# Graph network stack: the key and query weight products in two blocks, with the first state's transposes between them

**Trace summary.** How to read it: one execution, slowest core, us unless ns; L and a number is a source line. 1 busy time by engine, 2 the same in 40 slices (tenths; PEclk the granted TensorE clock), 3 DMA queues, 4 the chain that set the end, 5 groups by cost and what they waited for, 6 DMA issues and landing times.

```text
span 246.0 us, 5689 instructions; the slowest of 8 cores (243.9 to 246.0 us)
## 1 busy us (share of the span) xinstructions
PE 233.2 (95%) x1689; PEld 160.1 (65%) x1689; DVE 215.4 (88%) x734; ACT 202.8 (82%) x546; POOL 128.7 (52%) x149
## 2 busy tenths in 40 slices
PE   7699868999999999999999999999999999999993
PEld 3597346885879697797698575565465555645571
DVE  2366999999999999899997889799979899788995
ACT  4538999999999999999996786988869876966870
POOL 4145499578699888753746557262111502063063
PEclk9859999999999999999999999999999999999999
DMA  4895000000000000000000000000000000000014
GB/s 133 210 235 143 3 0 3 1 1 4 0 4 0 3 3 0 0 3 1 4 0 3 0 1 3 0 3 1 0 3 1 3 0 0 3 0 1 3 43 129
DMA packets 9951, 5.82 MB, mean 24 GB/s; under 512 B 321, under 2 KB 9793, under 8 KB 9922
## 3 DMA queue, kind: packets, MB, share of 16 engines
q1 hardware_dynamic: 7794, 4.42, 7.1%
q10 hardware_dynamic: 2128, 1.05, 1.5%
HBM read 4.42 MB, written 1.05 MB: 22 GB/s over the span
## 4 chain that ended last, share of the span: by engine, by line
PE 82%; DVE 8%; ACT 4%; issue 3%; POOL 1%; DVEq 0%; ACTq 0%; POOLq 0%
PE banks L512 14%; PE banks L514 14%; PE banks L513 14%; PE banks L656 12%; PE banks L645 5%; PE banks L764 3%; PE banks L751 3%; PE banks L524 2%; DVE logit L1328 2%; PE banks L624 2%; PE banks L698 2%; PE banks L533 1%; PE banks L709 1%; PE banks L544 1%; PE banks L588 1%
## 5 line engine op out<-in xcount | busy, mean ns | idle before, releaser
L919 ACT ACTIVATE prob<-prob,negmax 128x128 f32<-128x128 f32 x128 | 49.8, 405 | 0.1
L1134 POOL TENSOR_TENSOR prob<-prob,rowinv 128x512 f32<-128x512 f32 x30 | 34.0, 1152 | 10.2 <-DVE rowinv L1352 10.0
L656 PE MATMUL banks<-u_t,probT 128*128 128x128 f32 x256 | 31.3, 277 | 0.0
L656 PEld LDWEIGHTS banks<-u_t,probT 128*128 128x128 f32 x256 | 30.1, 192 | 1.3 <-DVE probT L1358 0.2
L1328 DVE CUSTOM_DVE_ANT_0 logit<-banks,l_mask_t 128x128 f32<-128x128 f32 x128 | 28.0, 284 | 1.0 <-PE banks L624 1.0
L1182 POOL TENSOR_TENSOR hs_lo<-hs,hs_hi 128x512 f16<-128x512 f32 x10 | 12.5, 1251 | 30.0 <-DVE hs_hi L1506 12.0
L919 ACT ACTIVATION_READ_ACCUMULATOR prob<-prob,negmax 128x1 f32 x128 | 26.1, 204 | 0.0
L512 PE MATMUL banks<-agg_hi_t,wih_hi 128*128 128x512 f16 (+1 forms) x63 | 23.2, 369 | 0.4 <-DVE agg_lo_t L1445 0.4
L512 PE MATMUL banks<-hs_hi,whh_hi 128*128 128x512 f16 (+1 forms) x63 | 23.2, 369 | 0.1
L514 PE MATMUL banks<-hs_hi,whh_lo 128*128 128x512 f16 (+1 forms) x63 | 23.2, 369 | 0.0
L514 PE MATMUL banks<-agg_hi_t,wih_lo 128*128 128x512 f16 (+1 forms) x63 | 23.2, 369 | 0.0
(11 more groups left out here) (215 smaller groups left out, 676.2 us busy)
## 6 DMA issues: line engine op xcount, KB each, us to landing
xw<-in_x SPq DMA_DIRECT2D x4, 256.0 KB, 7.0
adj_in<-in_adj SPq DMA_DIRECT2D x4, 256.0 KB, 7.5
out<-xw ACTq DMA_DIRECT2D x3, 256.0 KB, 2.4
weight_sb<-in_weight SPq DMA_DIRECT2D x1, 589.5 KB, 8.0
fc_sb<-in_fc SPq DMA_DIRECT2D x2, 256.0 KB, 6.0
fc_sb<-in_fc SPq DMA_DIRECT2D x1, 512.0 KB, 8.0
gru_sb<-in_gru SPq DMA_DIRECT2D x1, 512.0 KB, 9.8
out<-xw ACTq DMA_DIRECT2D x2, 128.0 KB, 2.3
```

What stands on the lines that cost most here:

```text
L656: last = mm(bank_of(st)[:, 0:D], probT[:, b % RPT, cols(h)], u_t[:, b % RU, cols(h)], start=(h == 0), stop=(h == HEADS - 1))
L919: a.activation(prob[:, b % RP, cols(h)], prob[:, b % RP, cols(h)], ACT.Exp, scale=sign, bias=negmax[:, b % RP, h:h + 1], accum_out=rowsum[ ...
L1134: p.tensor_tensor(four(prob[:, b % RP, c]), four(prob[:, b % RP, c]), rowinv[:, b % RP, 4 * half:4 * half + 4].unsqueeze(2) .broadcast_to( ...
```

**Starting point.**

| what | value |
|---|---|
| time, median of three | 248.61 us |
| the profiled execution's own time | 248.04 us |
| its span on core 7, the slowest | 246.0 us |
| spans of cores 0 to 7 | 245.7, 244.6, 244.0, 244.0, 244.0, 245.8, 243.9, 246.0 us |
| busy share: TensorE, VectorE, ScalarE, GpSimd | 95%, 88%, 82%, 52% |
| granted TensorE clock (PEclk), first five slices of 6.15 us, in tenths | 9, 8, 5, 9, 9 |

**Task.**

```python
h = jnp.maximum(_layernorm(x, axis=-1), 0.0)
feat_proj = (feats @ fc_w + fc_b).reshape(bs, n, HEADS, dim).transpose(0, 2, 1, 3)
q = feat_proj @ q_w + q_b
k = feat_proj @ k_w + k_b
logits = q + jnp.swapaxes(k, -1, -2)
masked = logits + (1.0 - adj_mat[:, None]) * NEG
masked = jax.nn.leaky_relu(masked, negative_slope=0.01)
attn = jax.nn.softmax(masked, axis=-1)
out = attn @ feat_proj
...
out = out @ fp_w + fp_b + feats
return jax.nn.sigmoid(out)
```

**Modification.** PQ becomes two steps. PQ:0 (heads 0 to 3) stands ahead of the transposes HT:0,0 and waits for the first weight load; PQ:1 (heads 4 to 7) stays after PB and waits for the second. Both write the same bank, and each signals once, so that ScalarE waits for the second signal before it reads. No matmul is added or dropped.

```diff
 ORDER = {
     "tensor": """
-        PH:0@0 PH:1@1 PH:2@0 HT:0,0@1 PB@0 PQ@2 PG:0@3 PG:1@4 KQ:0@2 ...
+        PH:0@0 PH:1@1 PH:2@0 PQ:0@2 HT:0,0@1 PB@0 PQ:1 PG:0@3 PG:1@4 KQ:0@2 ...
...
-            "PQ": lambda: [(wkq_lo_ready, 1)],
+            "PQ": lambda half: [(wkq_lo_ready, 1)] if half == 0 else [],
...
                     elif kind == "PQ":
+                        half = st[1]
                         pe.wait_ge(*first_loaded.at(0))
-                        pe.wait_ge(*fc_loaded[0].at(0))
-                        for free in bank_free(st):
-                            pe.wait_ge(*free)
-                        for h in range(HEADS):
-                            if h == HEADS // 2:
-                                pe.wait_ge(*fc_loaded[1].at(0))
-                            last = mm(bank_of(st)[:, 2 * h:2 * h + 2], fcwT_sb[:, h, :], qkw_sb, start=True, stop=True)
+                        pe.wait_ge(*fc_loaded[half].at(0))
+                        if half == 0:
+                            for free in bank_free(st):
+                                pe.wait_ge(*free)
+                        for h in range(4 * half, 4 * half + 4):
+                            last = mm(bank_of(("PQ", 0))[:, 2 * h:2 * h + 2], fcwT_sb[:, h, :], qkw_sb,
+                                      start=True, stop=True)
                         last.then_inc(wkq_product.sem, 1)
...
-                        act.wait_ge(*wkq_product.at(0))
-                        q, k = q_and_k(bank_of(st))
+                        act.wait_ge(*wkq_product.at(1))
+                        q, k = q_and_k(bank_of(("PQ", 0)))
```

More of the change, by code:

```diff
@@ L111 @@
     "tensor": """
-        PH:0@0 PH:1@1 PH:2@0 HT:0,0@1 PB@0 PQ@2 PG:0@3 PG:1@4 KQ:0@2 PO@5 U:0@4,2 S:0@0,1 HT:0,1@3 PS@4 S:1@6,7 PW:0@2
+        PH:0@0 PH:1@1 PH:2@0 PQ:0@2 HT:0,0@1 PB@0 PQ:1 PG:0@3 PG:1@4 KQ:0@2 PO@5 U:0@4,2 S:0@0,1 HT:0,1@3 PS@4 S:1@6,7 PW:0@2
         PW:1@5 PW:2@0 U:1@1,6 U:2@7,1 S:2@6,7 S:3@2,3 KQ:1@4 ADJ:0@6 HT:0,2@7 U:3@2,3 PW:3@1 PT:0@6,4 KQ:2@7 S:4@5,6
```

**Effect.** The edit hardly moved the run time (-0.44%).

The changed kernel takes 247.18 us (median of six, 246.61 to 247.63) against 248.27 us before (median of six, 247.69 to 248.68). The ratio is 0.9956 with a 95% interval of 0.9938 to 0.9974: faster by 0.4%, about 1.1 us. The experiments ran in two later sets, in which the cores ended less evenly, and their ratios leave disturbed executions out; so ratios are compared there, and spans only within one set of runs, unless the text says otherwise.

What follows compares the result with a forecast made beforehand. TensorE's queue was taken to bound the start; half the products leaving the path gives 1.7 us on the slowest cores, 0.9 on quick ones. It counted 1.9: 248.6 - 1.9 = 246.7 us, 8 in 10 between 245.2 and 248.3.

Steps and rivals of the forecast that it cites:

- a shorter stretch of TensorE ahead of G: TensorE's queue before G: the products' length is path, and four of the eight heads move ahead of the transposes.
- The term for the quick cores: Products at full clock: half of 1.95 us leaves the path, 0.9 us, of which G's load may take back 0.3.
- G's own weight load: G needs the third weight load, put at about 11.7 us; it hardly binds, taking back perhaps 0.3 us on quick cores.
- The moved block itself: Four heads ahead of the transposes, about 0.9 us at full clock, fit mostly into TensorE's idle time before 9.41 us.
- the start reaches the end one for one: From start to kernel end: core 7's products take 1.45 us longer than core 4's, it starts 0.4 later, ends 2.0 later.
- the 1.7 us for the slowest cores: Products ahead of G at a clock near 0.5 take 3.40 us; half leaves the path, 1.7 us.
- the strongest way to the other side: Clock drop shifts over G and KQ products on all cores, or one core stays half-clocked 2 us longer: 249.3 us; slower 0.11.
- up to 1.5 us on G from less idle time: G on a slow core: less idle time may keep full clock longer, up to another 1.5 us; it may equally not.

**Why the prediction was right in its direction and range, and too high in its size.**

The prediction was 246.7 us, 1.9 us less than 248.61; the measured gain was 1.1 us (ratio 0.9956, 0.9938 to 0.9974).

**The main cause was named rightly: a shorter stretch of TensorE ahead of G.** G is the product of the heads' weights with those of the output, and the first keys and queries stand behind it in TensorE's queue. Four of the eight heads' key and query weight products leave that stretch. With those four heads left out altogether and nothing put ahead of the transposes, the kernel took 0.9946 (0.9921 to 0.9971) of the time before; with the idle time filled by the same four heads and all eight computed again in their old place, 1.0009 (0.9981 to 1.0036). The shorter stretch alone gives the whole gain, the filling alone none.

**The term for the quick cores held.** It said that half of 1.95 us, some 0.9 us, leaves the path, and that G's own weight load may take back 0.3. In the profiles the median start of G over the eight cores went from 12.4 us (between 12.37 and 12.46) to 11.7 us (between 11.61 and 11.87), and two cores waited 0.37 and 0.71 us for that load. The moved block itself fitted only mostly into the idle time, as forecast: where the first weight load came late it pushed the transposes, to 9.68 and 9.61 us on two cores, against 9.01 on the earliest.

**From the first logit on, the start reaches the end one for one.** (The logits are the sums of the first keys and queries, the first result that the whole start leads to.) The span minus the start of the first logit on VectorE is 222.5 us on core 7 before (246.0 - 23.50), and 222.3 and 222.4 us on cores 2 and 3 after (242.2 - 19.87, 245.5 - 23.11), though these two lie 3.3 us apart at the end. From G's start it does not, as the next step shows.

**The mis-sized step was the 1.7 us for the slowest cores.** The prediction took the slowest cores to be those that run the products at half clock (3.40 us), and let half of that reach the end. (The other 0.2 us of its 1.9 have no term of their own.) Three things came in its place.

- On low-clocked cores the half clock now covers the first keys and queries too. TensorE on core 3 of a repeated run of the changed kernel (mean clock 0.982, span 246.0 us), and below it the last row for core 7 before (the two are from different sets of runs; columns: start and duration in us, engine, line; L544 are the products, L533 is G, L512 begins the first keys and queries, and L568, L567 before, is the step behind them):

```profile
11.46 1.51 PE L544 MATMUL banks<-first_sb,fc_sb 128*128 128x2 f32 x8
12.84 3.76 PE L533 MATMUL banks<-fc_sb 128*128 128x128 f32 x16
16.39 0.63 PE L512 MATMUL banks<-hT_hi,wq_hi 128*128 128x512 f16 x1
...
18.84 2.00 PE L568 MATMUL banks<-fc_sb,fcb_rep 128*128 128x128 f32 x16
```

```profile
19.09 2.00 PE L567 MATMUL banks<-fc_sb,fcb_rep 128*128 128x128 f32 x16
```

From the start of the products to G it is 1.38 us (12.84 - 11.46), against 3.26 before (14.10 - 10.84): the 1.7 us are won there, 1.88 in fact. But the first keys and queries take 2.45 us (18.84 - 16.39), against 1.43 (19.09 - 17.66): from 18.0 to 18.5 us this core has a clock of 0.50, where core 7 before had 1.00 again. That gives back 1.02 us. The transposes also started 0.63 us later (10.04 against 9.41), after 1.41 us of idle time, so not for the moved block. What is left at the first logit is 0.25 us (23.25 against 23.50). Four more cores that lost the clock ahead of G show the same, with 2.04 to 2.55 us for the keys and queries in the traces of three variants with the short stretch, against 1.47 and 1.55 on the other two slow cores before. With the idle time filled and the stretch long, two cores had 2.15 and 2.27 us as well, so it goes with the place of the half-clock time rather than with the short stretch alone. No run isolates it. It is part of what the prediction named as the strongest way to the other side, a drop that covers G and the keys and queries, though only on some cores.
- Cores with a low mean clock (below 0.987) did not vanish, and the time of such a core fell little: a median span of 245.9 us against 246.0 before in the repeated run, 245.3 against 246.0 with the wait named below removed, 245.4 against 245.9 with the four heads left out. What fell is their number: 19 of 88 cores (22%) of the repeated run against 76 of 176 (43%) beside them. One is enough to set the time of an execution.
- The slowest core changes its kind. In 6 of 17 executions of the changed kernel it was one whose mean clock was 0.987 or higher, against 2 of 22 and 6 of 34 in the two sets of the kernel before. In the first profile of the changed kernel, core 3 has the full clock and ends at 245.5 us, because VectorE waited 1.77 us for the third group's input load with the low part of G behind it in its queue; core 0, the slowest at 245.6 us, waited 1.34 us for it. Before the change the same wait was seen as well (1.28 us on core 5), but there TensorE's long block covered most of it: the keys and queries started only at 17.29 us, and the first logit came no later than on the slow cores without the wait (23.25 us against 23.34 and 23.50). With the wait removed and its work left in place, the slowest core was a low-clocked one in all 12 executions. The ratio then fell by only a further 0.0017, inside the uncertainty of 0.0025, so the loss to this wait is seen but not sized.

On the quickest cores TensorE is no longer what the first keys and queries wait for. On core 2 it was idle for 0.54 us until VectorE had the low part of the query weights, on core 3 for 0.92 us.

**The clock's part was left open, and it came with the short stretch more than with the filled idle time.** The prediction allowed up to 1.5 us on G from less idle time. G took 2.02 or 2.03 us on three cores after the change, against 2.96 to 3.76 on the eight cores before. But with the idle time filled and the stretch long, no core of 88 had a mean clock of 0.995 or more, against 25 of 272 before; with the stretch short and nothing put into the idle time, 14 of 96 had, and only 20 of 96 were below 0.987, against 121 of 272 before. So fewer cores had a low clock when the stretch of narrow products ahead of G was short, with the idle time filled or not. These products were four columns wide where nothing filled the idle time and two wide elsewhere; whether their number, their width or the earlier start of G matters was not separated. Nor is the idle time cleared of a part: the three slow cores before, which were at half clock by 11.5 us, had idled 1.79 to 1.98 us ahead of the transposes, the other five 0.53 to 1.05.

The two levels, full and half, are those that the Trainium skill names as 2.4 and 1.2 GHz ("TensorE: Matmul & The Clock Gate", "What's actually happening"). It also says there that the watching of activity does not start with the kernel, so that the point of a change varies from run to run. The rows of before fit that, where one and the same program lost the clock at about 11 us on core 7 (mean 0.53 from 11 to 12 us) and after 13 us on core 3 (0.59 from 13 to 14 us); but these two cores had also idled for 1.98 and 0.53 us, so the rows do not single it out.

How much of the 1.1 us is the length itself and how much G at full clock was not separated: a shorter stretch brings both.

**What to carry to other kernels.**

When a stretch ahead of a dependent stage is shortened, look in the other engines' in-order queues for the wait that now ends last: here it was a statistics step that waited for a later load ahead of work on the path, and a low-part step on VectorE. Don't move such a step by its wait alone; where its data are in time, it may fill another wait, and behind it it becomes path. When a step ahead is shortened at half clock, look which step the half clock covers afterwards: here 1.88 us won ahead of G became 0.86 us behind the keys and queries. With eight cores, judge each kind of core by itself and then ask what the slowest will be, since removing a loss from most cores moves the time only as far as the next-slowest kind allows.

**What the runs showed of the hardware.**

VectorE's products of keys and heads took 1.28 us for two instructions when GpSimd was idle, 1.54 us when GpSimd was busy for 0.51 us of them, and 2.63 us when it was busy throughout. Windows of the changed kernel over exactly these instructions, cores 7, 2 and 3 (columns: busy time of TensorE, its weight loads, VectorE, ScalarE, GpSimd, each with its instructions; then granted clock, DMA share, GB/s):

```profile
18.37:19.65 1.28, 1.28 (x7) 0.57 (x7) 1.28 (x2) 1.26 (x5) 0.00 (x0) 1.00 0.87 229
```

```profile
17.62:19.16 1.54, 1.54 (x9) 0.67 (x8) 1.54 (x2) 1.51 (x5) 0.51 (x2) 1.00 1.03 294
```

```profile
19.88:22.51 2.63, 1.18 (x4) 0.32 (x4) 2.63 (x2) 1.55 (x4) 2.63 (x3) 1.00 0.57 120
```

GpSimd's own instructions are longer there too:

```profile
19.25 1.04 POOL L1123 TENSOR_TENSOR xw<-xw,half_col 128x512 f32<-128x512 f32 x1
20.25 1.71 POOL L1128 TENSOR_TENSOR h0b<-hn,l_bias 128x512 f32<-128x512 f32 x1
21.92 1.48 POOL L1123 TENSOR_TENSOR xw<-xw,half_col 128x512 f32<-128x512 f32 x1
23.37 1.26 POOL L1128 TENSOR_TENSOR h0b<-hn,l_bias 128x512 f32<-128x512 f32 x1
```

The same step takes 1.71 us beside VectorE's and 1.26 us after it, the other 1.48 against 1.04. The Trainium skill ("SBUF — State Buffer", "SBUF: two separate sides") says that a VectorE instruction with two SBUF inputs and a GpSimd instruction that reads SBUF take turns on a shared pair of ports, each for its whole length; that both sides are longer here agrees, and so does core 2, where only VectorE, which started second, is longer (GpSimd's step beside it took 1.04 us). This is how a late load costs more than its wait: the 1.77 us of core 3 moved the keys' products under GpSimd's work and cost up to 1.3 us more (2.63 - 1.28).

The clock fell to half while TensorE was busy without a gap: in the run with the idle time filled, core 7 had full clock and a busy time of 1.00 us from 12 to 13 us, all on two-column products, and a clock of 0.55 in the next microsecond. TensorE had last been idle before 10.54 us, for 1.32 us.
